# Phase stage and tail in another order, squares summed over planes ahead of the matmul with ones

## The edit

- Loads of the tail: the copy of `r_x` (`x`) and the first `top_x` tile go first, then the two `meas` tiles; `post` and `top_z` move down.
- ScalarE: the table of the reciprocal root is loaded by a spare instruction before the second `split_attended`; `take(0)` comes after three of the four negations and before the split of weight tile 5; `take` of tiles 1 to 5 comes before the work on earlier tiles that stood ahead of it; `keep_features(0)` moves from behind `take(7)` to behind `inverse(7)`; tiles 4 and 5 share one `inverse`. Each amplitude root follows its own square.
- VectorE: the split of tile 5 comes behind the first unit vector, the other two splits behind one more `compare` or unit vector; tiles 4 and 5 are done in one instruction where two were, and the four `apply` of the first half become one.
- The 4 planes of squares of each half are added to one (GpSimd for the first half, VectorE for the second), so that the matmul with ones takes 1 plane instead of 4.
- TensorE: one `top_x` piece instead of three before `measure(0, ...)`, more of them later; the product with `top_z` runs with the input plane outermost and starts a plane as soon as it is there.

```diff
--- before.py
+++ after.py
@@ -54,8 +54,8 @@
 SPLIT = len(STREAM)
 RING = 6
 
-HEAD = {("meas", 0): (2, 0), ("meas", 1): (2, 1), ("top_x", 0): (3, 0), ("top_x", 1): (3, 1), ("top_x", 2): (4, 0),
-        ("top_x", 3): (4, 1), ("x", 0): (6, 0), ("post", 0): (5, 0), ("top_z", 0): (5, 1), ("top2", 0): (6, 1)}
+HEAD = {("x", 0): (2, 0), ("top_x", 0): (2, 1), ("meas", 0): (3, 0), ("meas", 1): (3, 1), ("top_x", 1): (4, 0),
+        ("top_x", 2): (4, 1), ("top_x", 3): (5, 0), ("post", 0): (5, 1), ("top_z", 0): (6, 0), ("top2", 0): (6, 1)}
 HEAD_TILES = [which for which in HEAD if which[0] not in ("x", "top2")]
 
 
@@ -157,6 +157,7 @@
         meas_sq = at_kb("meas_sq", 145, [P, 2, 2, 2, P])
         amp = at_kb("amp", 149, [P, DK, P])
         norm = at_kb("norm", 151, [P, 2, P])
+        sq_part = [at_kb(f"sq_part{c}", 163 + c, [P, 2, P]) for c in range(HALVES)]
         post_n = at_kb("post_n", 152, [P, D])
         z_out = at_kb("z_out", 154, [P, DK, P])
         h1 = at_kb("h1", 156, [P, DK, P])
@@ -216,6 +217,7 @@
         head_in = {which: sem(f"{which[0]}{which[1]}_in") for which in HEAD}
         ones_set = sem("ones_set")
         summed, f_done, f_sq_done = sem("summed"), sem("f_done"), sem("f_sq_done")
+        sq_step = [sem(f"sq_step{c}") for c in range(HALVES)]
         norm_sum, norm_step = sem("norm_sum"), sem("norm_step")
         measured, meas_squared, amp_step, amp_done = sem("measured"), sem("meas_squared"), sem("amp_step"), sem("amp_done")
         posted, z_turned, z_done = sem("posted"), sem("z_turned"), sem("z_done")
@@ -338,6 +340,12 @@
 
                 nc.gpsimd.memset(ones[:, :], 1.0).then_inc(ones_set, 1)
                 nc.gpsimd.memset(spare, 1.0).then_inc(spare_set, 1)
+                pool.wait_ge(f_sq_done, 1)
+                nc.gpsimd.tensor_tensor(sq_part[0][:, :, :], f_sq[0][:, 0:HK, :], f_sq[0][:, HK:2 * HK, :],
+                                        ALU.add).then_inc(sq_step[0], 1)
+                pool.wait_ge(sq_step[0], 1)
+                nc.gpsimd.tensor_tensor(sq_part[0][:, 0, :], sq_part[0][:, 0, :], sq_part[0][:, 1, :],
+                                        ALU.add).then_inc(sq_step[0], 1)
 
             @block.scalar
             def _(act):
@@ -450,12 +458,13 @@
                     act.activation(unit[:, c, n, :, :], both, ACT.Square).then_inc(squares, 1)
                     act.activation(z[:, c, n, :, :], both, ACT.Copy).then_inc(free, 1)
 
-                def inverse(t):
+                def inverse(t, m=1):
                     c, n = divmod(t, NT)
-                    act.wait_ge(sq_sum, t + 1)
-                    act.activation(unit[:, c, n, 0, :], mag[:, c, n, :], ACT.Abs_reciprocal_sqrt).then_inc(rough, 1)
-                    act.wait_ge(rough, 2 * t + 1)
-                    act.activation(unit[:, c, n, 1, :], unit[:, c, n, 0, :], ACT.Square).then_inc(rough, 1)
+                    act.wait_ge(sq_sum, t + m)
+                    act.activation(unit[:, c, n:n + m, 0, :], mag[:, c, n:n + m, :],
+                                   ACT.Abs_reciprocal_sqrt).then_inc(rough, m)
+                    act.wait_ge(rough, 2 * t + m)
+                    act.activation(unit[:, c, n:n + m, 1, :], unit[:, c, n:n + m, 0, :], ACT.Square).then_inc(rough, m)
 
                 def begin_weights(c, n):
 
@@ -545,33 +554,42 @@
                         split(at("int", kt))
                 split_attended(0)
                 split(at("int", 4))
+
+                act.wait_ge(spare_set, 1)
+                act.activation(spare[:, 0:1], spare[:, 1:2], ACT.Abs_reciprocal_sqrt).then_inc(spare_set, 1)
                 split_attended(1)
                 act.wait_ge(a_lo_done, 2 * DK)
                 negate(0)
                 negate(1)
+                negate(2)
+                take(0)
+                negate(3)
+                inverse(0)
                 split(at("int", 5))
-                negate(2)
-                negate(3)
-
-                for t in range(INT):
-                    take(t)
-                    if t == NT + 2:
-                        begin_weights(1, 1)
-                    if t == INT - 1:
-                        keep_features(0)
-                        begin_weights(1, 2)
-                    inverse(t)
-                    if t + RING < INT:
-                        split(at("int", t + RING))
-                    if t == 1:
-                        begin_weights(0, 1)
-                    if t == NT - 1:
-                        begin_weights(0, 2)
-                    if t == NT:
-                        begin_weights(0, NT - 1)
+                take(1)
+                inverse(1)
+                split(at("int", 6))
+                take(2)
+                begin_weights(0, 1)
+                inverse(2)
+                split(at("int", 7))
+                take(3)
+                begin_weights(0, 2)
+                inverse(3)
+                take(4)
+                begin_weights(0, 3)
+                take(5)
+                inverse(4, 2)
+                take(6)
+                begin_weights(1, 1)
+                inverse(6)
+                take(7)
+                begin_weights(1, 2)
+                inverse(7)
+                keep_features(0)
                 begin_weights(1, NT - 1)
 
-                act.wait_ge(spare_set, 1)
+                act.wait_ge(spare_set, 2)
                 act.activation(spare[:, 0:1], spare[:, 1:2], ACT.Sqrt).then_inc(spare_set, 1)
 
                 keep_features(1)
@@ -579,13 +597,12 @@
                     act.wait_ge(measured, b + 1)
                     act.activation(meas_sq[:, b, :, :, :].rearrange("p r k b -> p (r k b)"), ps[:, B_MEAS + b, :],
                                    ACT.Square).then_inc(meas_squared, 1)
-                for b in range(2):
                     act.wait_ge(amp_step, 2 * b + 2)
                     act.activation(amp[:, 2 * b:2 * b + 2, :], meas_sq[:, b, 0, :, :], ACT.Sqrt).then_inc(amp_done, 1)
                 act.wait_ge(stat_step, 9)
                 act.activation(dev[:, 2:3], dev[:, 2:3], ACT.Sqrt).then_inc(std_done, 1)
 
-                act.wait_ge(spare_set, 2)
+                act.wait_ge(spare_set, 3)
                 act.activation(spare[:, 0:1], spare[:, 1:2], ACT.Gelu).then_inc(spare_set, 1)
                 act.wait_ge(z_turned, 1)
                 for k in range(DK):
@@ -694,29 +711,30 @@
                             scalar=o_bias[:, r, mt:mt + 1], in1=a_hi[:, r, :, mt, :].bitcast(F32),
                             op0=ALU.add, op1=ALU.subtract).then_inc(a_lo_done, 1)
 
-                def add_squares(t):
+                def add_squares(t, m=1):
                     c, n = divmod(t, NT)
-                    dve.wait_ge(squares, t + 1)
-                    dve.tensor_tensor(mag[:, c, n, :], unit[:, c, n, 0, :], unit[:, c, n, 1, :],
-                                      ALU.add).then_inc(sq_sum, 1)
-
-                def unit_vector(t):
+                    dve.wait_ge(squares, t + m)
+                    dve.tensor_tensor(mag[:, c, n:n + m, :], unit[:, c, n:n + m, 0, :], unit[:, c, n:n + m, 1, :],
+                                      ALU.add).then_inc(sq_sum, m)
+
+                def unit_vector(t, m=1):
 
                     c, n = divmod(t, NT)
-                    root, by = unit[:, c, n, 0, :], factor[:, t % 2, :]
-                    dve.wait_ge(rough, 2 * t + 2)
-                    dve.tensor_tensor(unit[:, c, n, 1, :], mag[:, c, n, :], unit[:, c, n, 1, :],
-                                      ALU.mult).then_inc(refined, 1)
-                    dve.wait_ge(refined, 2 * t + 1)
+                    some = slice(n, n + m)
+                    by = factor[:, t % 2:t % 2 + m, :]
+                    dve.wait_ge(rough, 2 * (t + m))
+                    dve.tensor_tensor(unit[:, c, some, 1, :], mag[:, c, some, :], unit[:, c, some, 1, :],
+                                      ALU.mult).then_inc(refined, m)
+                    dve.wait_ge(refined, 2 * t + m)
                     if t >= 2:
 
-                        dve.wait_ge(units, t - 1)
-                    dve.scalar_tensor_tensor(out=by, in0=unit[:, c, n, 1, :], scalar=3.0, in1=root, op0=ALU.subtract,
-                                             op1=ALU.mult).then_inc(refined, 1)
-                    dve.wait_ge(refined, 2 * t + 2)
-                    dve.wait_ge(free, t + 1)
-                    dve.tensor_tensor(unit[:, c, n, :, :], z[:, c, n, :, :], by.unsqueeze(1).broadcast_to([P, 2, HALF]),
-                                      ALU.mult).then_inc(units, 1)
+                        dve.wait_ge(units, t + m - 2)
+                    dve.scalar_tensor_tensor(out=by, in0=unit[:, c, some, 1, :], scalar=3.0, in1=unit[:, c, some, 0, :],
+                                             op0=ALU.subtract, op1=ALU.mult).then_inc(refined, m)
+                    dve.wait_ge(refined, 2 * (t + m))
+                    dve.wait_ge(free, t + m)
```

(65 more changed lines are left out.)

## The computation

```python
sr = enc(er_W1, er_b1, er_g1, er_be1, er_W2, er_b2)      # (B, 4, 512)
si = enc(ei_W1, ei_b1, ei_g1, ei_be1, ei_W2, ei_b2)
...                                                      # complex attention over the 4 states
attn_r = out_r @ Wo_r.T + bo_r
attn_i = out_i @ Wo_i.T + bo_i
R = einsum('bnd,ned->bne', attn_r, int_Wr) - einsum('bnd,ned->bne', attn_i, int_Wi)
I = einsum('bnd,ned->bne', attn_r, int_Wi) + einsum('bnd,ned->bne', attn_i, int_Wr)
phase = arctan2(Ii * Rj - Ri * Ij, Ri * Rj + Ii * Ij)    # for each pair i, j of states
f = cos(phase) * strength[..., None]
sup_r = einsum('bijd,bjd->bd', f, R)
sup_i = einsum('bijd,bjd->bd', f, I)
norm = sqrt(sum(sup_r ** 2 + sup_i ** 2, axis=-1, keepdims=True) + 1e-08)
sup_r, sup_i = sup_r / norm, sup_i / norm
mr = sup_r @ meas_Mr.T - sup_i @ meas_Mi.T
mi = sup_r @ meas_Mi.T + sup_i @ meas_Mr.T
amp = sqrt(mr ** 2 + mi ** 2)
z = gelu(_ln(amp @ post_W.T + post_b, post_g, post_be))
h = maximum(concatenate([z, r_x], axis=1) @ W_top1 + b_top1, 0)
h = maximum(h @ W_top2 + b_top2, 0)
y = h @ W_top3
```

## The kernel as it stood

| | before |
|---|---|
| time, median of 3 runs | 417.19 us (416.53 to 419.74) |
| the profiled execution: its time | 415.44 us |
| its span, slowest core | 413.5 us (cores 410.3 to 413.5) |
| granted TensorE clock of the cores | 0.996 to 1.000 |
| TensorE busy | 389.7 us (94%) |
| VectorE busy | 289.8 us (70%) |
| ScalarE busy | 269.5 us (65%) |
| GpSimd busy | 16.7 us (4%) |
| HBM read | 95.08 MB, 230 GB/s over the span |

### Its profile

The page is one execution under the profiler, slowest core; times in us unless marked ns, Lnnn a source line. Parts: engine busy times, 40 slices in busy tenths (PEclk is TensorE's granted clock), DMA queues, the critical chain, the costliest instruction groups (busy, mean ns, idle before and its releaser), DMA issues.

```text
span 413.5 us, 5286 instructions; the slowest of 8 cores (410.3 to 413.5 us)
## 1 busy us (share of the span) xinstructions
PE 389.7 (94%) x2217; PEld 318.4 (77%) x2217; DVE 289.8 (70%) x280; ACT 269.5 (65%) x294; POOL 16.7 (4%) x21
## 2 busy tenths in 40 slices
PE   2889899899998999999999999999999999989997
PEld 1566577677786777877888887888878999989987
DVE  2587678769977699697567984367798368889330
ACT  4564665999659996778756974664784676433123
POOL 3003400000000000000000000030000000000000
DMA  7999999999999999997599720502202549791000
GB/s 216 331 351 323 327 345 342 330 347 331 341 331 342 342 334 334 345 341 268 181 324 349 265 103 2 185 22 101 104 0 101 199 171 311 236 284 74 0 2 0
DMA packets 14665, 95.50 MB, mean 231 GB/s; under 512 B 1767, under 2 KB 1800, under 8 KB 3496
## 3 DMA queue, kind: packets, MB, share of 16 engines
q1 hardware_dynamic: 14354, 94.90, 68.1%
q0 software_dynamic: 288, 0.27, 0.4%
HBM read 95.08 MB, written 0.08 MB: 230 GB/s over the span
## 4 chain that ended last, share of the span: by engine, by line
PE 48%; ACT 17%; DVE 15%; DMA 15%; issue 2%; SPq 1%; DVEq 0%; ACTq 0%
DMA raw<-w_stream 15%; ACT w_hi L348 8%; PE ps L970 7%; PE ps L965 6%; PE ps L967 6%; DVE w_lo L609 5%; PE ps L929 5%; PE ps L930 4%; PE ps L931 4%; ACT h L373 3%; PE ps L923 2%; PE ps L924 2%; PE ps L925 2%; DVE dot L732 2%; PE ps L1146 2%
## 5 line engine op out<-in xcount | busy, mean ns | idle before, releaser
L609 DVE TENSOR_TENSOR w_lo<-raw,w_hi 128x2048 fp32r<-128x2048 f32 x79 | 180.1, 2290 | 60.0 <-ACT w_hi L348 59.8
L348 ACT ACTIVATE w_hi<-raw 128x2048 fp32r<-128x2048 f32 x79 | 151.8, 1927 | 61.8 <-DMA raw<-w_stream 61.6
L970 PE MATMUL ps<-w_lo,x_hi 128*128 128x512 f32 x124 | 35.8, 410 | 5.1 <-DVE w_lo L609 5.1
L970 PE MATMUL ps<-w_lo,h_hi 128*128 128x512 f32 x128 | 35.4, 398 | 2.8 <-DVE w_lo L609 2.5
L965 PE MATMUL ps<-w_hi,x_hi 128*128 128x512 f32 x124 | 34.3, 398 | 3.0 <-ACT w_hi L348 3.0
L965 PE MATMUL ps<-w_hi,h_hi 128*128 128x512 f32 x128 | 34.7, 393 | 0.0
L970 PEld LDWEIGHTS ps<-w_lo,x_hi 128*128 128x128 f32 x124 | 21.5, 188 | 17.0 <-DVE w_lo L609 13.7
L967 PE MATMUL ps<-w_hi,h_lo 128*128 128x512 f32 x128 | 34.3, 389 | 0.0
L967 PE MATMUL ps<-w_hi,x_lo 128*128 128x512 f32 x124 | 33.2, 389 | 0.0
L970 PEld LDWEIGHTS ps<-w_lo,h_hi 128*128 128x128 f32 x128 | 23.2, 188 | 10.9 <-DVE w_lo L609 6.7
L965 PEld LDWEIGHTS ps<-w_hi,x_hi 128*128 128x128 f32 x124 | 22.4, 188 | 10.5 <-ACT w_hi L348 4.6
(11 more groups left out here) (171 smaller groups left out, 619.2 us busy)
## 6 DMA issues: line engine op xcount, KB each, us to landing
raw<-w_stream SPq DMA_DIRECT2D x79, 1024.0 KB, 11.4
head_top_x<-w_stream SPq DMA_DIRECT2D x4, 1024.0 KB, 9.9
head_meas<-w_stream SPq DMA_DIRECT2D x2, 1024.0 KB, 9.3
x_raw<-xT SPq DMA_DIRECT2D x4, 256.0 KB, 11.3
raw<-w_stream SPq DMA_DIRECT2D x4, 256.0 KB, 6.6
head_x<-xT SPq DMA_DIRECT2D x1, 1024.0 KB, 8.1
head_post<-w_stream SPq DMA_DIRECT2D x1, 1024.0 KB, 11.1
head_top_z<-w_stream SPq DMA_DIRECT2D x1, 1024.0 KB, 13.8
```

The lines of the kernel that those rows point to most:

```text
L348: act.activation(w_hi[:, s % RING, :], raw[:, s % RING, :], ACT.Identity).then_inc(hi_done, 1)
L609: dve.tensor_tensor(w_lo[:, s % RING, :], raw[:, s % RING, :], w_hi[:, s % RING, :].bitcast(F32), ALU.subtract).then_inc(lo_done, 1)
L970: last = pe.matmul(ps[:, base + j, :], hi[:, k, :], wl[:, j * BANK:(j + 1) * BANK], start=False, stop=False)
```

## Expected

TensorE was taken as the bound from the first rotation to the end. Later measuring 0.7, plus top_x pieces 1.8, less ones 1.6, less a 0.2 us wait gave 0.7 us longer: 417.8 us, range 415.4 to 419.8 us.

## Measured

Run time went up by 0.53%.

| | before | after |
|---|---|---|
| median time, 17 runs of each | 417.18 us | 419.44 us |
| ratio, 95% interval | | 1.0053 (1.0041 to 1.0065) |
| span of the profiled core | 413.5 us | 416.9 us |
| TensorE busy | 389.7 us | 390.6 us |
| VectorE / ScalarE / GpSimd busy | 289.8 / 269.5 / 16.7 us | 290.5 / 269.5 / 19.6 us |

The change costs 0.5%, about 2.2 us, well clear of the noise. Runs in which some cores' mean clock was near 0.93 or lower are left out of every ratio here; that leaves the first three experiments one or two times each and the fourth none, so of that one the cores at full clock are read instead.

A forecast was written before the change was run, and what follows sets the result against it.

The forecast's parts named there:

- the likeliest class: Whole kernel: a time within 1% of the kernel before, given an 89% chance.
- TensorE waits for the features, which move behind the root: Before first-half measuring: features follow the last reciprocal root, and TensorE idles about 3.6 us instead of 1.12.
- VectorE's chain is 3.7 us ahead: Unit vectors and comparisons, first half: 2.5 us ahead plus a 1.21 us wait gone, so the root ends at 370.9.
- Measuring starts 0.7 us later: First half's measuring on TensorE: starts near 371.5 instead of 370.81.
- a longer idle stretch: On TensorE: named as what could make the kernel slower by over 1%, a 7% chance.
- Fourteen of sixteen matmuls with ones go, 1.6 us: Sums of squares on TensorE: fourteen of sixteen matmuls with ones disappear, at 8 in 0.9 us, saving 1.6 us.
- TensorE is the bound to the end, and VectorE's chain is not what it waits for: From first rotation to end: TensorE bounds; VectorE's chain runs beside it, and its end is not what TensorE awaits.
- the 0.16 us wait: TensorE's wait before the last transposes, subtracted in the forecast as 0.2 us.
- two pieces of the product with r_x (top_x) behind it 1.8 us: Two top_x pieces moved behind the first measuring on TensorE: 8 matmuls of 0.11 us each, adding 1.8 us.
- The prediction's own sum of 0.7 us: Whole kernel: 0.7 + 1.8 - 1.6 = 0.9 us, less a 0.2 us wait, so 0.7 us longer.
- The way named for the other side: If VectorE's chain gains 6 us, not 3.7: features without notable idle time, no r_x wait, kernel at 415.2 us.

The follow-up runs named there:

- the first three experiments: Kernel after with first-half features taken early again, 413.24 us; kernel after with 14 unread matmuls in TensorE's wait, 416.76 us; kernel before with features late, 421.54 and 421.76 us.
- the fourth: Kernel before with only the plane sums of the change added; on two cores at full clock, 47.1 and 47.2 us from the last rotation to the end.

## Afterwards

### Why the prediction was right, and what it missed

The time before was 417.18 us; forecast were 417.8 us, a range of 415.4 to 419.8 and 89% for a change within 1%. Measured were 419.44 us, 0.53% slower. The range and the likeliest class held; the size, 0.6 us, was 1.6 us too small.

The main cause: ScalarE takes the first half's features only after the last reciprocal root, so TensorE waits 3.17 us for them, and on six of eight cores its granted clock is then 0.50 for a while (on the slowest core from 372.29 to 375.70 us of the span), so that the same work, the first measuring, takes 8.9 to 9.0 us instead of 7.38. With only that step put back in front, the kernel took 413.52 us beside 415.8 us of the kernel before (ratio 0.9942): the rest of the change, taken together, is a gain. Of that rest only the plane sums were run apart.

- "TensorE waits for the features, which move behind the root": right, and it is the mechanism of the loss. Forecast was an idle time of about 3.6 us; it was 3.17 us.
- "VectorE's chain is 3.7 us ahead": the root ended at 371.67 instead of 374.62, only 3.0 us ahead in position, but the rotations of that core ended 1.3 us later (366.31 against 365.03). Counted from the end of the rotations, 9.6 us became 5.4 us: 4.2 us ahead.
- "Measuring starts 0.7 us later": from the last rotation to the measuring it was 5.78 us on the core profiled before and 5.98 us after, 0.2 us more. On four other cores it was 4.4 us before, so there the delay is 1.6 us. The forecast took one core for all; but that core is one of the three slowest, so the sum for them holds.
- The step that failed, and the term that was missing from the sum: the prediction priced the idle time as idle time alone, and put a longer idle stretch only among the chances. The lower clock behind it costs 9.01 - 7.38 = 1.6 us. With matmuls of no use in the gap the measuring started as late and took 7.38 us, and the stretch from the last rotation to the end was 49.0 us instead of 50.6. The range held because it reached 2.0 us above the forecast, not because this term was in it.
- "Fourteen of sixteen matmuls with ones go, 1.6 us": a wrong count. Each half has 8 rows with ones before and 2 after, so twelve rows of 0.11 us go, 1.3 us, and that is what they save in the kernel after (50.3 us without the plane sums, 49.0 with them, from the last rotation to the end on cores with full clock). In the kernel before, the same plane sums alone left that stretch at 47.1 us.
- "TensorE is the bound to the end, and VectorE's chain is not what it waits for": wrong for the second half's states. Before, on all eight cores, TensorE's last transposes began 0.05 to 0.06 us behind the end of VectorE's last weighted state; the 0.16 us wait was all that showed of it. With the plane sums alone TensorE waited 1.1 us there, which lost what the first half's sum gave, and beside GpSimd's adds VectorE's chain came 0.6 us later, which took back what the second half's sum gave. In the kernel after, the last weighted state is there 16.3 us behind the last rotation and TensorE comes to it at 21.9 to 23.5 us, so there the savings ahead of it count. Most of that room is TensorE's own lateness: before, the last weighted state was there at 18.5 to 19.9 us. What the faster chain gives the kernel after is an earlier root: with the features moved behind the root in the kernel before alone, measuring began 8.8 to 10.0 us behind the last rotation instead of 5.98.
- The sum with these sizes, for the slowest cores, from the last rotation on: measuring 0.2 us later, 1.6 us of lower clock, two pieces of the product with r_x (top_x) behind it 1.8 us, less 1.3 us of ones and 0.2 us of wait. That is 2.1 us, and 50.6 - 48.5 = 2.1 us was measured. (The prediction's own sum of 0.7 us would have made 417.9 us, not 417.8.)

The way named for the other side, features without idle time and 415.2 us, is what the early features give: 0.58% below the kernel before, where 415.2 us would be 0.47%. It needed no chain faster than that of the kernel after, only the other order of two steps on ScalarE. With them TensorE's last transposes begin 18.6 us behind the last rotation on all eight cores and the last weighted state is there at 16.4, where it came at 19.9 on the slowest cores before; by these rows the faster chain pays there.

### What to carry to other kernels

When an engine's steps are reordered, look for each result that the busiest engine consumes and ask what now stands ahead of it in program order: here a wait of 2.7 us for another chain came between a sum that was ready and the copy that TensorE needed. Price a gap in TensorE twice, the gap and the slower matmuls behind it, and keep work of its own (here the pieces of the last product) in front of such a wait rather than behind it; no run here moved those pieces back, but useless matmuls in the gap gave back the clock. A wait of a few tenths on another engine can mark a second bound: look when that engine's result was ready, on every core. Work saved ahead of such a place counts only if the other engine has room, and work handed to a third engine can cost it that room.

### What the runs showed of the hardware

- Waits of nearly one length had different ends. In the kernel after, all of those read lasted 3.17 to 3.19 us; six cores lost the clock and two did not. Without the plane sums, waits of 3.17 to 3.20 us gave 7.38, 9.01 and 10.25 us for the same first measuring. What picks the case was not tested. With the longer waits of 3.7 to 4.9 us (features taken late, in the kernel before) all eight cores lost it.
- GpSimd and VectorE slow each other. The two adds of GpSimd took 0.72 and 0.52 us with the features early, and 0.90 and 1.85 us in the kernel after, where VectorE multiplies 1536 elements at that time:

```profile
372.99 0.90 POOL L344 TENSOR_TENSOR sq_part<-f_sq 128x256 f32<-128x256 f32 x1 [96.01 <-ACT f_sq L486]
373.97 1.85 POOL L347 TENSOR_TENSOR sq_part<-sq_part 128x128 f32<-128x128 f32 x1
```

```profile
373.34 2.17 DVE L750 TENSOR_TENSOR dot<-unit 128x1536 f32<-128x1536 f32 x1
375.54 1.09 DVE L754 TENSOR_TENSOR dot<-dot 128x768 f32<-128x768 f32 x1
```

The same two VectorE instructions took 1.76 and 0.96 us before, and again in the kernel after without the plane sums: 0.5 us in all, here off the path. With the plane sums alone in the kernel before, the adds met VectorE at another place, took 1.18 and 0.78 us, and made two of its instructions 0.5 us longer in all (0.69 and 0.43 us became 1.10 and 0.56), this time on the path. The Trainium skill, in GPSIMD Engine Reference, section "1. Specifications", says that GpSimd shares its SBUF interfaces with VectorE and contends with VectorE instructions that have two SBUF inputs; the `TENSOR_TENSOR` rows agree.
